# Shared expert of an MoE block: from 18 token tiles to groups of 384 tokens with the weights stationary

**Profile.** The page is one execution under the profiler, slowest core; times in us unless marked ns, Lnnn a source line. Parts: engine busy times, 40 slices in busy tenths (PEclk is TensorE's granted clock), DMA queues, the critical chain, the costliest instruction groups (busy, mean ns, idle before and its releaser), DMA issues.

```text
span 2581.3 us, 28350 instructions
## 1 busy us (share of the span) xinstructions
PE 2380.3 (92%) x7648; PEld 1238.7 (48%) x7649; DVE 1316.8 (51%) x2016; ACT 1013.3 (39%) x2037; POOL 1232.3 (48%) x1086
## 2 busy tenths in 40 slices
PE   6889898888988898878999999999999999999995
PEld 4455455555555555444444444444444444444443
DVE  3999999999999999991321111111111111111112
ACT  5778777787777777752110111101110111011110
POOL 4899999999999999881060000111111111111110
PEclk8999999999999999999999999999999999999997
DMA  5212222222222222221003001231313133131116
GB/s 181 68 62 80 72 74 78 66 81 73 69 77 72 78 71 71 77 76 51 24 18 123 25 28 67 76 119 22 119 24 122 24 122 109 37 122 24 24 21 155
DMA packets 69266, 186.07 MB, mean 72 GB/s; under 512 B 10080, under 2 KB 15304, under 8 KB 66336
## 3 DMA queue, kind: packets, MB, share of 16 engines
q1 hardware_dynamic: 57424, 160.06, 18.4%
q0 software_dynamic: 11728, 24.73, 5.0%
HBM read 158.14 MB, written 26.62 MB: 72 GB/s over the span
## 4 chain that ended last, share of the span: by engine, by line
PE 52%; ACT 15%; issue 13%; POOL 8%; DVE 6%; DMA 4%; SPq 0%; POOLq 0%; ACTq 0%; DVEq 0%
PE pair L1504 29%; PE single L1516 16%; ACT WALL L823 6%; DVE WALL L1067 4%; DMA u<-xrows,gix 2%; POOL WALL L568 2%; PE pair L1380 2%; POOL dtu L472 1%; POOL dt L465 1%; POOL dt L468 1%; DVE pair L1055 1%; PE pair L1486 1%; ACT L664 1%; ACT L676 1%; PE pair L1527 1%
## 5 line engine op out<-in xcount | busy, mean ns | idle before, releaser
L1504 PE MATMUL pair<-WALL,z 128*128 (+1 forms) x1952 | 850.2, 593 | 3.3 <-ACT z L885 3.3
L568 POOL TENSOR_TENSOR WALL<-WALL 128x768 f32<-128x768 f32 x384 | 693.9, 1820 | 65.8 <-PE pair L1380 44.0
L1067 DVE TENSOR_TENSOR_SCAN WALL<-WALL,carry,pair 128x384 f32<-128x384 f32 x640 | 611.2, 996 | 0.0
L1504 PEld LDWEIGHTS pair<-WALL,z 128*128 128x128 f32 x1952 | 366.9, 190 | 443.0 <-issue 441.4
L1380 PE MATMUL pair<-WALL,ident 128*128 128x384 f32 x1536 | 560.2, 489 | 1.6 <-DVE pair L1055 1.0
L823 ACT ACTIVATE WALL<-dt,An 128x384 f32<-128x384 f32 x768 | 421.6, 605 | 141.1 <-POOL dt L468 135.9
L891 ACT ACTIVATE dt<-pair 128x512 f32<-128x512 f32 x122 | 72.8, 597 | 814.2 <-PE pair L1504 814.2
L1380 PEld LDWEIGHTS pair<-WALL,ident 128*128 128x128 f32 x1536 | 284.3, 192 | 149.3 <-issue 21.8
L1194 DVE SCALAR_TENSOR_TENSOR dtu<-dt,tab,pair 128x512 f32<-128x512 f32 x86 | 64.3, 748 | 548.9 <-ACT dt L891 548.9
L1203 DVE COPY absx<-pair 128x512 f32<-128x512 f32 x61 | 42.2, 692 | 394.0 <-PE pair L1527 394.0
L1516 PE MATMUL single<-WALL,absx 128*128 (+1 forms) x488 | 221.7, 597 | 2.9 <-issue 1.8
(11 more groups left out here) (226 smaller groups left out, 2247.4 us busy)
## 6 DMA issues: line engine op xcount, KB each, us to landing
WALL<-crows SPq DMA_DIRECT2D x192, 384.0 KB, 3.4
WALL<-in_L_ffn_w_dram SPq DMA_DIRECT2D x24, 2048.0 KB, 13.8
X<-in_x_dram SPq DMA_DIRECT2D x4, 1152.0 KB, 6.6
xrows<-rows SPq DMA_DIRECT2D x24, 192.0 KB, 3.5
u<-xrows SPq DMA_DIRECT2D x18, 256.0 KB, 2.7
WALL<-yrows SPq DMA_DIRECT2D x4, 1152.0 KB, 15.2
out_dram<-X SPq DMA_DIRECT2D x8, 576.0 KB, 10.3
WALL<-in_L_ffn_sw_dram SPq DMA_DIRECT2D x2, 2048.0 KB, 17.1
```

Of the source, the lines that this page charges most:

```text
L568: pool.tensor_tensor(hC[m], hs[:, (NS * j + n) % HRING, :, :], Cs[G % 3][:, n % CG, :].unsqueeze(1).to_broadcast([P, HALF, T]), ALU.mult). ...
L1067: scan = nv.tensor_tensor_scan(hs[:, m, h, :], dA[(NS * j + n) % AHEAD][:, h, :], dBu[h], init, ALU.mult, ALU.add)
L1504: last = mm(bank[2 * w + q][:, :], xT[k][:, r, :], WALL[:, ds(off + (w * RR * I + r * I + q * 512), 512)], start=(r == 0), stop=(r == RR - 1))
```

**Starting point.**

- median of 3 runs: 2584.08 us (2583.78 to 2584.3)
- the profiled execution's own time: 2583.06 us
- its span: 2581.3 us
- PE busy: 2380.3 us (92%), 7648 instructions
- PEld (weight load) busy: 1238.7 us (48%)
- DVE busy: 1316.8 us (51%)
- ACT busy: 1013.3 us (39%)
- POOL busy: 1232.3 us (48%)
- end of the last scan: about 1161 us
- end of the last tile's last product: about 2539 us

**Computes.**

```python
x = x + mamba_block(_ln_c(x), ...)         # x: (4, 512, 24, 24), the scan over 4 x 2304 steps
t = _to_tokens(x)                          # 4 * 576 = 2304 tokens of 512 channels
xf = _ln_t(t)
scores = softmax(xf @ gate_w.T)            # E = 8 experts, the best K = 2 of each token
act = silu(xf @ w1[e]) * (xf @ w3[e])      # routed: 512 -> 1024, for the two experts of a token
y = sum over the two of weight * (act @ w2[e])
shared = (silu(xf @ sw1) * (xf @ sw3)) @ sw2   # shared expert: every token
x = _from_tokens(t + y + shared)
```

**Change tried.** The normalised chunks are also stored with channels on partitions, in a new DRAM tensor `xcols`. The shared expert becomes 6 groups of 384 tokens. In a group, 128x128 blocks of the weights are stationary and 384 tokens move; silu and product run on 128x384; in the down product every fourth column of `sw2` is stationary, and its output, channels on partitions, is added from PSUM onto X. There are no transposes in a group. Five groups run before the routed tiles, the first of them between the last steps of the scan stage; the sixth runs behind the routed tiles, with the shared weights loaded a second time into WS1 and the transposes of the end placed between its blocks. `yrows` is preset with zeros, since only routed rows are added to it. The 43 routed tiles keep their code.

```diff
-    SHT = TOK // P
-    NT = SHT + RTT
+    NT = RTT
+    CPG = T // CP
+    NG = NCH // CPG
+    BEFORE = NG - 1
+    NB = I // P
...
+    xcols = nc.dram_tensor("xcols", (P, RR, TOK), fp32, kind="Internal").ap()
...
+            sp.dma_start(yrows.rearrange("(a p) c -> p a c", p=P),
+                         zz[:, 3, 0:C].unsqueeze(1).to_broadcast([P, TOK // P + 1, C])).then_inc(s_zero, 16)
...
+            def store_x(g):
+                sp.wait_ge(b_xn, g + 1)
+                sp.dma_start(xcols[:, :, ds(g * CP, CP)], cen2).then_inc(b_xs, 16)
...
+            def load_group(G):
+                sp.wait_ge(b_xs, 16 * CPG * (G + 1))
+                sp.dma_start(gx[buffer_of(G)], xcols[:, :, G * T:(G + 1) * T]).then_inc(g_ld[buffer_of(G)], 16)
...
-            def load_tile(t, k):
-                sp.dma_start(xin[k], xrows[ds(t * P, P), :]).then_inc(t_x[k], 16)
...
-            for q in range(2, E + 1):
+            for q in range(2, E + 2):
...
+                for dst, src in weights_of(q % (E + 1), (WS0, WS1)[q % 2]):
...
+            def group_silu(G, ib):
+                n = NB * G + ib
+                sc.wait_ge(g_h, n + 1)
+                after(sc, g_act, n - 1)
+                nsc.activation(rb[:, ib % 2, :], bank[bank_pair(n)][:, 0:T], ACT.Silu).then_inc(g_sil, 1)
...
+            def group_act(G, ib):
+                n = NB * G + ib
+                v.wait_ge(g_sil, n + 1)
...
+                nv.tensor_tensor(gact[G % 2][:, ib, :], rb[:, ib % 2, :], bank[bank_pair(n) + 1][:, 0:T],
+                                 ALU.mult).then_inc(g_act, 1)
...
+            def group_add(G, r):
+                n = RR * G + r
+                v.wait_ge(g_yps, n + 1)
+                for lo, width, b, at_pix in pieces(G):
+                    xv = X[:, b * RR + r, at_pix:at_pix + width]
+                    done = nv.tensor_tensor(xv, xv, bank[4 + n % 2][:, lo:lo + width], ALU.add)
+                done.then_inc(g_y, 1)
...
+            softmax_and_greater()
+            group_act(1, 0)
+            group_add(0, 0)
+            choose(0, E // 2)
+            group_add(0, 1)
+            choose(E // 2, E)
+            group_add(0, 2)
+            chosen()
+            group_add(0, 3)
+            weights_of_the_two()
+            group_act(1, 1)
+            take_counts()
...
+            def group_up(G, ib, ws=WS0):
+                n = NB * G + ib
...
+                lo = bank_pair(n)
+                for w in range(2):
+                    for r in range(RR):
+                        at_col = w * RR * I + r * I + ib * P
+                        last = mm(bank[lo + w][:, 0:T], ws[:, at_col:at_col + P], gx[buffer_of(G)][:, r, :],
+                                  start=(r == 0), stop=(r == RR - 1))
+                last.then_inc(g_h, 1)
+
+            def group_down(G, r, ws=WS0):
+                n = RR * G + r
+                if r == 0:
+                    pe.wait_ge(g_act, NB * (G + 1))
+                after(pe, g_y, n - 1)
+                for k in range(IK):
+                    w2k = ws[:, 2 * RR * I + k * C:2 * RR * I + (k + 1) * C].rearrange("p (c r) -> p r c", r=RR)
+                    last = mm(bank[4 + n % 2][:, 0:T], w2k[:, r, :], gact[G % 2][:, k, :],
+                              start=(k == 0), stop=(k == IK - 1))
+                last.then_inc(g_yps, 1)
...
+            group_up(0, 7)
+            group_up(1, 0)
+            pe.wait_ge(s_w2, 16)
+            for r in range(RR):
+                group_down(0, r)
+            group_up(1, 1)
+            counts()
+            for ib in range(2, NB):
+                group_up(1, ib)
...
+            tile(NT - 1, 0, ahead=False)
+            pe.wait_ge(t_act, 2 * NT)
+            pe.wait_ge(s_w, 32 + 48 * (E + 1))
+            group_up(NG - 1, 0, WS1)
+            down(NT - 1)
...
+            for ib in range(1, NB):
+                group_up(NG - 1, ib, WS1)
+                if ib >= NB // 2:
+                    for g in range((ib - NB // 2) * JC, (ib - NB // 2 + 1) * JC):
+                        chunk_transposes(g)
+            for r in range(RR):
+                group_down(NG - 1, r, WS1)
```

More of the change, by code:

```diff
@@ L218, in bass_metaformer_mamba_moe_kernel @@
         r_gix, r_aix = sem("r_gather_index"), sem("r_add_index")
-        t_x = [sem("t_x_loaded0"), sem("t_x_loaded1")]
+        b_xs = sem("b_normalised_stored")
+        g_ld = [sem(f"g_x_loaded{k}") for k in range(3)]
+        g_h, g_sil, g_act = sem("g_h_in_psum"), sem("g_silu"), sem("g_act")
+        g_yps, g_y = sem("g_y_in_psum"), sem("g_y_added")
         t_xps, t_xT = sem("t_x_transposed"), sem("t_xT_copied")
@@ L235, in flat, with cols, buffer_of, bank_pair @@
             return t[:, :, :].rearrange("p h t -> p (h t)")
[L236 to L242, removed]
+        xin = [zz[:, k, 0:C] for k in range(2)]
+        xT = [u2[:, k, 0:C].rearrange("p (r t) -> p r t", r=RR) for k in range(2)]
+        sil = [dd[:, k, 0:512] for k in range(2)]
+        act = [dd[:, 2 + k, 0:512] for k in range(2)]
+        actT = [soft[:, k, 0:512].rearrange("p (k t) -> p k t", k=4) for k in range(2)]
+        yout = [soft[:, 2 + k, 0:512] for k in range(2)]
+        def cols(t):
+            return t.rearrange("p a b -> p (a b)").rearrange("p (r t) -> p r t", t=T)
+        gx = [cols(u2[:, :, :]), cols(zz[:, 0:2, :]), cols(zz[:, 2:4, :])]
+        gact = [cols(soft[:, :, :]), cols(dd[:, :, :])]
+        def buffer_of(G):
+            return 2 if G == NG - 1 else G % 2
+        def bank_pair(n):
+            return 4 if n == 1 else 2 if n % 2 == 0 else 0
+        def pieces(G):
+            lo, hi = G * T, (G + 1) * T
+            while lo < hi:
+                b = lo // PIX
+                n = min(hi, (b + 1) * PIX) - lo
+                yield lo - G * T, n, b, lo - b * PIX
+                lo += n
         ysum = [WALL[0:CP, b * JC * C:(b + 1) * JC * C].rearrange("p (j c) -> p j c", j=JC) for b in range(B)]
@@ L357, in batch @@
                             store_c(g + 1, 1 - k)
+                        if q == NS // CG - 1 and not (first and j < 2):
+                            store_x(g - 2)
             batches(sp, batch)
             store_rows(NCH - 3, 1)
-            for k in range(2):
-                sp.wait_ge(b_out[k], 16 * (NCH // 2 - 2))
+            def load_group(G):
+                sp.wait_ge(b_xs, 16 * CPG * (G + 1))
+                sp.dma_start(gx[buffer_of(G)], xcols[:, :, G * T:(G + 1) * T]).then_inc(g_ld[buffer_of(G)], 16)
             sp.wait_ge(m_du, NCH)
             sp.wait_ge(f_dtu, NCH)
-            def load_tile(t, k):
-                sp.dma_start(xin[k], xrows[ds(t * P, P), :]).then_inc(t_x[k], 16)
[L369 to L380, removed]
+            load_group(0)
+            sp.wait_ge(b_yd, NCH - 1)
+            load_group(1)
+            store_x(NCH - 2)
             store_rows(NCH - 2, 0)
+            store_x(NCH - 1)
             store_rows(NCH - 1, 1)
[L383 to L386, removed]
+            sp.wait_ge(b_ops, NCH)
+            load_group(NG - 1)
+            for G in range(2, BEFORE):
+                sp.wait_ge(g_h, NB * (G - 1))
+                load_group(G)
             sp.wait_ge(r_done, 1)
@@ L640, in add_rows @@
                                         in_=yout[k], in_offset=None, compute_op=ALU.add).then_inc(t_add[k], 16)
-            for t in range(SHT, SHT + 2):
+            for t in range(3):
                 gather(t, t % 2)
[L643 to L649, removed]
+            add_rows(0, 0)
+            gather(3, 1)
+            add_rows(1, 1)
+            with pool.Fori(1, (NT - 3) // 2) as t2:
                 for k in range(2):
@@ L873, in _ @@
             back_rsqrt(NCH - 2)
+            group_silu(0, 0)
+            sc.wait_ge(f_cst, 16 * NCH)
+            group_silu(0, 1)
             out_copy(NCH - 1)
             rows_copy(NCH - 2, 0)
+            group_silu(0, 2)
             logits(NCH - 2, M1)
@@ L878, in _, with y_copy, tile @@
             square(NCH - 1, b_cen, b_sq, cen2, sq2, b_var)
+            group_silu(0, 3)
+            exp_and_ln()
+            back_rsqrt(NCH - 1)
+            group_silu(0, 4)
+            group_silu(0, 5)
+            rows_copy(NCH - 1, 1)
+            group_silu(0, 6)
+            logits(NCH - 1, M1)
+            group_silu(0, 7)
+            sc.wait_ge(r_ch, 2)
+            nsc.activation(rt[1], rt[0], ACT.Exp).then_inc(r_exp, 1)
+            for G in range(1, BEFORE):
+                for ib in range(NB):
+                    group_silu(G, ib)
             def xT_copy(t, k):
                 sc.wait_ge(t_xps, t + 1)
-                if isinstance(t, int) and t == 0:
-                    sc.wait_ge(b_yd, NCH)
-                nsc.activation(xT[k].rearrange("p r t -> p (r t)"), bank[4][:, :], ACT.Copy).then_inc(t_xT, 1)
+                ps = bank[7] if isinstance(t, int) and t == 0 else bank[4]
+                nsc.activation(xT[k].rearrange("p r t -> p (r t)"), ps[:, :], ACT.Copy).then_inc(t_xT, 1)
```

(235 more changed lines are left out.)

118 lines of the change are left out of this document (54 added, 64 removed).

**Predicted.** The prediction took TensorE's time, its waits and the tail to bound the kernel. Minus 18 us for transposes, 17 for a load wait and 14 for the tail, the front cancelling, gave minus 49: 2535 us, between 2517 and 2554.

**Outcome.** The edit saved 2.3% of the run time.

The kernel after takes 2523.99 us (median of 4 runs, 2522.19 to 2524.56), the kernel before 2584.19 us (now also of 4 runs); the ratio is 0.9766, with an interval of 0.9749 to 0.9783. That is 60 us less, and 11 us under the predicted 2535.

The account below looks back on a forecast made before the run.

Parts of the forecast that it names:

- the forecast side: Whole kernel: the change makes it faster, chance 0.94, against same 0.02 and slower 0.04.
- the transposes: Shared tiles' work on TensorE: the transposes go when groups replace tiles, minus 18 us.
- the front: End of the scan stage: group 0 fills gaps, but its down products and the counts wait for VectorE; taken as cancelling.
- the tail: After the last product: 42 us before, 28 us left as the last group covers the row load and most stores, minus 14.
- What paces the shared work: Shared expert: TensorE sets the pace, 18 tiles taking 394 us against 376 us for six groups.
- The wait for a shared tile's load: Shared tiles: a load stands 17 us behind the first expert's weights; groups load ahead of them, minus 17 us.
- The way to the other side: Down product: strided weight loads not hidden, 384 instructions 0.16 us dearer each, 62 us, 2597 us; held unlikely, slower 0.04.

**Why the prediction came out as it did.**

The time, 2524 us, lies in the range (2517 to 2554) and on the forecast side, but two of the steps missed, and they missed in opposite directions. That the sum came within 11 us is in part luck: the gain was set too low by 6 us for the transposes, 11 for the front and 6 for the tail, and too high by 9 for a wait and by 3 for the start of the routed tiles.

**What paces the shared work: the mechanism right, the size of the transposes too small.** The prediction held that TensorE sets the pace, that 384-column instructions cost three quarters of 512-column ones, and that only the transposes go. An instruction measured 0.3225 us (0.325 predicted), a group 61.9 us (63), and the shared products take 371.5 us in place of 370.8. The transposes that went are the largest part of the gain: 216 of 0.109 us are 23.6 us, and putting as many of them back, with nothing waiting for them, made the kernel 24 us slower. Predicted was 18, because each group was taken 1 us too dear (its numbers are also rounded unevenly: 192 instructions of 0.325 us are 62.4 us, six groups of that 374, and not 376). Per moving column an instruction costs the same either way (0.3225 us / 384 and 0.429 us / 512 are both 0.84 ns), so the choice of the stationary operand changes nothing in a product's cost per token here. The Trainium skill, "FP8 and Floating Point Precision", section "TensorE Precision Notes", says that true float32 takes four passes through the array; the trace agrees: the two instructions of one float32 product of 384 columns take 0.645 us, and a bfloat16 instruction of 384 columns (96 partitions) in the scan stage is followed by the next one after 0.16 to 0.17 us (699.97 to 700.13, 799.76 to 799.93 us in the kernel before), a quarter.

**The wait for a shared tile's load, minus 17 us: the step that failed.** It took a 17.2 us transfer of the chain of waits as lost time. TensorE did another tile's products during most of it: it was idle for 5.7 us and lost some 2 us more in a slower restart. With only those weights loaded in three pieces between the tiles, the kernel before took 2575.6 us in place of 2583.7, so the wait was worth 7 to 8 us (7.8 at its place in the trace). In the kernel after, TensorE's waits behind 1160 us hold none for a load of the shared part. The chain names what ended last at each step; it doesn't say that the engine had nothing to do meanwhile. The Trainium skill, "Perfetto Trace Analysis", section "Optimization Strategy", advises to look for the gaps on the engine that limits and then for the semaphore behind each; read so, the one gap of 5.7 us gives most of the price, and the slower restart behind it the rest.

**The front, gain and loss cancelling: the other step that failed.** It was worth 11 us by the traces. The prediction had put the gaps that group 0 fills equal to new waits of its down products and of the counts for VectorE. Blocks of group 0 do fill the waits at the end of the scan stage (TensorE's waits between 1160 and 1240 us fell from 8.6 to 1.3 us), and the feared losses did not come: the down products of group 0 and the counts follow without a wait on the routing. Some 3 us of the gain, an estimate from the durations there, are the granted clock, which was 0.96 and 0.87 in 1157 to 1177 and 1177 to 1197 us before, with the idle time, and is 1.00 in both after: the first 32 up instructions before took 16.12 us, later ones 13.73. With these blocks moved to where the two first tiles had stood, the way to the counts grew by 7.3 us, by idle time and a lower clock in about equal parts, and the time by 6 (2529.7 us). Another 3.3 us, part of the 8.6, were waits of the first tiles for their own transposed inputs, which groups don't have.

**The tail, minus 14 us: the mechanism right, the size too small.** What is left at the end beside the last group's products is 22.7 us, not 28, in place of 42.4. The summed rows were there before the first transpose wanted them (the predicted 6 us of waiting were zero). With the sixth group run ahead of the routed tiles the end was 42.1 us again and the time 2542.0 us, 18 to 19 us more.

**The way to the other side, strided weight loads: rightly held unlikely, but close.** These loads take 0.309 us where contiguous ones take 0.190, and hide behind products spaced 0.3225 us apart. The 0.227 us that the prediction read from the strided loads of the end, of 96 partitions in place of 128, was too low for them, and its price of 0.16 us for each instruction stood on no row. Read without the stride, the products kept their 0.3225 us and the kernel took 2521.5 us, no difference that the runs can tell.

**Not foreseen:** the routed stretch is 2.6 us longer; its first tile now has no shared tile's products to hide its eviction and gating, and between its first two up products the chain goes through ScalarE and VectorE for about 3 us (1498.72 to 1501.70).

In sum: transposes 24, the tail 20, the front 11, the wait for the load 8, less 3 at the start of the routed tiles, are 60 us. The transposes, the tail (with the second load of the shared weights) and the wait were each moved by a run of its own, of the front the 7 us that its placing makes; the 3 at the routed start and the rest of the front are read from traces only.

**What to carry to other kernels.**

When weights become the stationary operand, count what disappears around the products, not the products: with float32 at 384 columns they cost the same (371.5 us in place of 370.8 here), and the gain came from transposes, an uncovered end and gaps. A block of work that depends on nothing nearby is worth most where the pacing engine waits: behind the last dependent stage, beside the final load and stores, or between the steps of a latency-bound stage. Price a wait by the idle time on the pacing engine's own timeline, and add what its next instructions lose to a lower granted clock (5.7 and some 2 us here); the length of the transfer in the chain (17.2 us) is not the price.

**What the runs showed of the hardware.**

- A stationary block of 128x128 float32 read at every fourth column loads in 0.309 us, a contiguous one in 0.190, both at the full granted clock. The Trainium skill, "TensorE: Matmul & The Clock Gate", section "LDWEIGHTS (loading the stationary operand)", states a load time that goes by the number of columns alone, about 0.107 us for 128 (an estimate from its formula); these runs differ from it in both forms, and the measurement decides.
- A PE wait of 5.7 us cost about 2 us more after it: in 1377 to 1407 us of the kernel before the granted clock was 0.89 on average, in the stretches on both sides 1.00, the higher level. With the wait removed it is 1.00 there too.
- Presetting 4864 KB of zeros in DRAM at the start (31.5 us to landing) didn't visibly delay the scan stage: the products of its last step start at 1161.04 us in the kernel after and at 1161.45 before. The seven traces spread over 5 us there, so a delay below that isn't excluded.
